# Two attention layers on eight cores: norms by VectorE, weight splits by GpSimd, values one key tile at a time

**Profiler page.** One profiled execution on the slowest core, in us unless ns is written; L12 is line 12 of the kernel. 1 busy time (PEld: TensorE's weight loads), 2 busy tenths in 40 slices (PEclk: granted clock), 3 DMA queues, 4 the chain that ended last, 5 costly groups with the idle time before them and its releaser, 6 DMA issues.

```text
span 657.3 us, 9353 instructions; the slowest of 8 cores (647.8 to 657.3 us)
## 1 busy us (share of the span) xinstructions
PE 562.9 (86%) x3511; PEld 414.2 (63%) x3511; DVE 368.9 (56%) x503; ACT 229.6 (35%) x440; POOL 188.3 (29%) x161
## 2 busy tenths in 40 slices
PE   2779898799989999999999968898779999999643
PEld 2756666577666666655555558898645666767522
DVE  5664647255757655446977954374564454557402
ACT  3522321223111111156877706562102333352240
POOL 1535306103140200020001103561242665875210
PEclk9798989799999999969999988898857999999855
DMA  8365424433338874284874035969079491300001
GB/s 253 124 204 140 185 55 171 123 133 97 135 118 239 255 175 129 65 201 103 224 168 154 1 129 160 265 173 229 39 203 246 96 197 61 129 1 1 9 1 37
DMA packets 49360, 89.21 MB, mean 136 GB/s; under 512 B 4815, under 2 KB 25423, under 8 KB 45149
## 3 DMA queue, kind: packets, MB, share of 16 engines
q1 hardware_dynamic: 49309, 88.55, 48.3%
HBM read 60.58 MB, written 27.93 MB: 135 GB/s over the span
## 4 chain that ended last, share of the span: by engine, by line
PE 53%; DVE 9%; DMA 7%; ACT 5%; POOL 3%; issue 3%; SPq 1%; POOLq 0%; ACTq 0%; DVEq 0%
PE ctx_acc L763 16%; PE att_pair L1283 10%; PE att_outs L1239 10%; DMA ffn_raw<-w2T 3%; PE att_pair L1157 3%; POOL ffn_w_lo L1442 2%; PE ctx_tops L715 2%; ACT att_probs L1082 2%; PE recur_z L2013 2%; DMA att_k_stack<-k_lo 2%; PE out_acc L1347 1%; DVE att_fold L586 1%; PE ffn_y L1557 1%; DMA ffn_raw<-w1T 1%; PE att_sum_ps L1246 1%
## 5 line engine op out<-in xcount | busy, mean ns | idle before, releaser
L1082 ACT ACTIVATE att_probs<-att_pair 128x540 f32<-128x540 f32 x192 | 106.4, 624 | 80.7 <-PE att_pair L1283 78.2
L1283 PE MATMUL att_pair<-att_q_stack,att_k_stack 97*128 97x270 f32 (+2 forms) x512 | 92.3, 315 | 6.6 <-ACT att_probs L1082 5.3
L1283 PEld LDWEIGHTS att_pair<-att_q_stack,att_k_stack 97*128 97x128 f32 (+2 forms) x512 | 73.3, 199 | 32.8 <-ACT att_probs L1082 24.8
L1239 PE MATMUL att_outs<-att_probs,att_v 128*32 128x270 f32 (+1 forms) x768 | 74.8, 415 | 0.0
L1100 POOL TENSOR_TENSOR att_sums<-att_sums,att_probs 128x540 f32<-128x540 f32 x46 | 62.8, 1364 | 22.6 <-ACT att_probs L1082 18.8
L1100 DVE TENSOR_TENSOR att_sums<-att_sums,att_probs 128x1080 f32<-128x1080 f32 x46 | 59.6, 1295 | 15.2 <-ACT att_probs L1082 13.5
L1131 DVE TENSOR_TENSOR kept_x<-kept_x,att_pair 128x540 f32<-128x540 f32 x60 | 43.0, 717 | 33.5 <-PE att_pair L1157 31.7
L763 PE MATMUL ctx_acc<-ctx_w_hi,ctx_x_hi 128*128 128x512 f32 x128 | 57.3, 448 | 0.0
L1001 POOL MEMSET att_k_stack<- 1x2048 f32 (+1 forms) x14 | 25.2, 1801 | 110.0 <-DMA k_lo<-ctx_out_lo 60.6
L763 PE MATMUL ctx_acc<-ctx_x_hi,ctx_w_hi 128*128 128x512 f32 x128 | 54.0, 422 | 1.0 <-DVE ctx_out_lo L571 0.7
L586 DVE TENSOR_TENSOR ctx_fold<-ctx_fold,ctx_tops 128x1080 f32<-128x1080 f32 x30 | 38.3, 1278 | 26.2 <-PE ctx_tops L715 25.1
(11 more groups left out here) (247 smaller groups left out, 1005.7 us busy)
## 6 DMA issues: line engine op xcount, KB each, us to landing
k_lo<-ctx_out_lo SPq DMA_DIRECT2D x32, 256.0 KB, 2.3
v<-ctx_out_rows SPq DMA_DIRECT2D x32, 256.0 KB, 2.7
att_k_stack<-k_hi SPq DMA_DIRECT2D x32, 256.0 KB, 5.9
att_v<-v SPq DMA_DIRECT2D x8, 1024.0 KB, 11.5
att_k_stack<-k_hi SPq DMA_DIRECT2D x16, 512.0 KB, 10.0
ctx_x_in<-ctx SPq DMA_DIRECT2D x4, 1024.0 KB, 7.2
k_hi<-ctx_out_hi SPq DMA_DIRECT2D x16, 256.0 KB, 2.1
att_k_stack<-k_lo SPq DMA_DIRECT2D x16, 256.0 KB, 6.0
```

The lines of the kernel that those rows point to most:

```text
L1082: act.activation(out, ring[X % len(ring)].rearrange("p (n t) -> p n t", n=2)[:, :, 0:TQ], ACT.Exp, scale=layer.scale).then_inc(self.probs_ ...
L1239: ins = pe.matmul(self.outs[h * HD:(h + 1) * HD, 0:TQ], self.v_sb[:, n % 2, kt, h * HD:(h + 1) * HD], new[:, h * TQ:(h + 1) * TQ], start=( ...
L1283: ins = pe.matmul(ring[X % len(ring)][:, h % 2 * TB:h % 2 * TB + TQ], k_st[s][0:rows, u * P:(u + 1) * P], q_st[s][0:rows, h, :], start=(s ...
```

**Timings so far.**

- time, median of 3 runs: 659.5 us (659.14 to 662.63)
- profiled execution: its time, its span: 659.14 us, 657.3 us (slowest core; the others from 647.8)
- TensorE busy: 562.9 us, 86% of the span
- VectorE, ScalarE, GpSimd busy: 368.9, 229.6, 188.3 us
- DMA: 89.21 MB, mean 136 GB/s
- chain that ended last: TensorE 53%, VectorE 9%, DMA 7%, ScalarE 5%, GpSimd 3%

**Reference program.**

```python
def _L0_xattn_ref(q_x, kv_x, ...):        # 16 heads of 32; x (2, 1024, 512), context (2, 2048, 512)
    q = layernorm(q_x, ln_q_g, ln_q_b) @ Wq.T
    kv = layernorm(kv_x, ln_kv_g, ln_kv_b) @ Wkv.T
    ...
    attn = jax.nn.softmax(jnp.einsum('bhqd,bhkd->bhqk', q, k) * scale, axis=-1)
    out = jnp.einsum('bhqk,bhkd->bhqd', attn, v)
    x = q_x + out @ Wo.T + bo
    h = jax.nn.silu(x @ W1.T + b1)        # 512 -> 2048 -> 512
    return x + h @ W2.T + b2
def _L1_xattn_ref(builder_state, base_state, ...):   # 8 heads of 64, on the result of layer 0
    x = residual + _mha(_layernorm(x, g1, beta1), _layernorm(base_state, g1, beta1), ...)
    U = (_layernorm(x, g2, beta2) @ W_in.T + b_in) @ Bmat
    # s = silu(s @ A.T) + u_t over 1024 steps, state of 64
    return residual + ssm_out + mod
```

**Patch.** All four norms of a context block are done by VectorE, where GpSimd did the last two of blocks 2 to 4; the statistics of block 2, its load and a weight's low part are a group earlier, and the steps of layer 0's maxima (`tops_at`) are laid anew. In layer 0 `burst=1` puts the values of one key tile behind each unit's first pair of scores. GpSimd splits the projection's weights in the third block of layer 0's attention and the first piece of W1 in the fourth. In the feed-forward VectorE does half of the low parts of the later W2 pieces. One head's keys of layer 1 are asked for before the queries of layer 1, not behind them.

```diff
-        self.stats_at = {at((self.K0, b, 2)): b + 1 for b in range(1, KB)}
+        self.stats_at = {at((self.K0, b, 1 if b == 1 else 2)): b + 1 for b in range(1, KB)}
...
-        self.load_at = {3: 2, at((self.V0, 1, 3)): 3, at((self.V0, 2, 3)): 4}
+        self.load_at = {2: 2, at((self.V0, 1, 3)): 3, at((self.V0, 2, 3)): 4}
...
-        self.low_at = {at((self.K0, 1, 1)): self.V0, at((self.V0, 2, 3)): self.K1, at((self.V0, 4, 3)): self.V1}
+        self.low_at = {at((self.K0, 1, 0)): self.V0, at((self.V0, 2, 3)): self.K1, at((self.V0, 4, 3)): self.V1}
...
-                places += [j] * (1 + j % 2)
-        kinds = [kind for kind, _, _ in self.steps]
-        self.tops_at, place = {}, iter(places)
-        for k, kind in enumerate(kinds):
-            if kind != "row":
-                j = next(place)
+                places += [j] * (1 + j % 2 if n == self.K1 else 2)
+        self.tops_at = {}
+        for k, j in zip(range(len(self.steps)), places):
             self.tops_at.setdefault(j, []).append(k)
...
     def gpsimd(self, pool, before=None):          # Context
-            if b > 1:
-                pool.wait_ge(self.rstd_done, b + 1)
-                for t in range(tiles // 2, tiles):
-                    pool.tensor_scalar(self.x_in[:, t, :], self.x_in[:, t, :], self.mv[:, t, 0:1], self.rstd[:, t:t + 1],
-                                       ALU.subtract, ALU.mult).then_inc(self.norm_done, 1)
...
         def norm(b):
-            for t in range(tiles if b < 2 else tiles // 2):
+            for t in range(tiles):
...
 LAYER0 = Layer(...
-               pe_units=((9, 13), (11, 13, 14, 15)), lag=2, ahead=0, burst=2,
+               pe_units=((9, 13), (11, 13, 14, 15)), lag=2, ahead=0, burst=1,
...
-        self.LATE_UNIT = self.LOW_UNIT - 3
+        self.LATE_UNIT = self.NORM_UNIT + 1
...
     def load_first_values(self, sp):
+        self.load_keys(sp, range(self.EARLY, self.EARLY + 1))
         self.load_values(sp, 0)
...
     def load_second(self, sp):
         sp.wait_ge(self.q_stored, 32)
         self.load_queries(sp, 1)
-        self.load_keys(sp, range(self.EARLY, self.EARLY + 1))
...
     def gpsimd(self, pool, before=None):          # Attention
-                if not self.layer.sums_by_vector and u in self.POOLED[n]:
-                    self.add_up(pool, n, u)
+                if not self.layer.sums_by_vector:
+                    if u in self.POOLED[n]:
+                        self.add_up(pool, n, u)
+                    continue
+                if n == KC - 2 and u == self.LATE_UNIT:
+                    for stage in self.late:
+                        stage.split(pool)
+                if n == KC - 1 and u == self.LATE_UNIT and before is None:
+                    self.following.split_first(pool)
...
     def vector(self, dve, before=None):           # Attention
-                if n == KC - 1 and u == self.LATE_UNIT:
+                if n == KC - 1 and u == self.LATE_UNIT and not self.layer.sums_by_vector:
                     for stage in self.late:
                         stage.split(dve)
...
-            if n == KC - 1 and before is None and self.following is not None:
-                self.following.split_first(dve)
...
-    def low(self, eng, q):
+    def low(self, eng, q, parts=range(KC)):
-        for k in range(KC):
+        for k in parts:
...
     def gpsimd(self, pool, before=None):          # FeedForward
-            self.low(pool, q)
+            self.low(pool, q, (0, 1) if q > 1 else range(KC))
...
     def vector(self, dve, before=None):           # FeedForward
-            if f in self.split_at and self.split_at[f] % 2 == 0:
-                self.low(dve, self.split_at[f])
+            if f in self.split_at:
+                q = self.split_at[f]
+                self.low(dve, q, (2, 3) if q % 2 else range(KC))
```

More of the change, by code:

```diff
@@ L271, in __init__ @@
             else:
-                places += [j] * (1 + j % 2)
-        kinds = [kind for kind, _, _ in self.steps]
-        self.tops_at, place = {}, iter(places)
-        for k, kind in enumerate(kinds):
-            if kind != "row":
-                j = next(place)
+                places += [j] * (1 + j % 2 if n == self.K1 else 2)
+        assert len(places) >= len(self.steps)
+        self.tops_at = {}
+        for k, j in zip(range(len(self.steps)), places):
             self.tops_at.setdefault(j, []).append(k)
```

**After the run.** Faster: a run takes 3.9% less time than it did.

| | before | after |
|---|---|---|
| time, median | 659.6 us (659.14 to 662.63) | 636.96 us (632.39 to 646.47) |
| ratio | | 0.961, 95% interval [0.954, 0.968] |
| profiled execution: time, span of the slowest core | 659.14, 657.3 us | 636.43, 634.6 us |
| median span of the eight cores | about 653.2 us | about 625.2 us |
| TensorE busy | 562.9 us, 86% | 563.8 us, 89% |

A forecast was written before the change was run, and what follows sets the result against it. TensorE was taken to bound the kernel nearly everywhere (86% busy), so only its waits pay. Five terms sum to 24 us; the likeliest time, a little short of that, was 637 us, with 629 to 647 us eight times in ten.

The forecast's parts named there:

- Context, forecast -6 us: Context: all four norms on VectorE end about 1.7 us sooner per block, first block's statistics start a group sooner; 6 us.
- Layer 0's attention, forecast -4 us: Layer 0's attention: spreading values feeds ScalarE, which idles 1.02 us, more evenly, less the cost of doubled changes; 4 us off.
- Projection, forecast -7 us: End of layer 0's attention: GpSimd's earlier splits remove the projection's 6.01 us wait and about 1 us of slow clock; 7 us.
- Feed-forward, forecast -2.5 us: Feed-forward: VectorE taking half of GpSimd's 5.38 us split in three of four pieces shortens the w2T chain; 2.5 us.
- Layer 1's attention, forecast -4.5 us: Layer 1's attention: the late key load starts before the queries, removing TensorE's 4.7 us wait; 4.5 us.
- The way in which the time could have ended slower: Layer 0's attention: doubled score-value changes cost 0.5 us in each of 64 units, 32 us; near 671 us.

The follow-up runs named there:

- the tables alone: Kernel before with only the context's tables changed (first block's statistics, load and low weight a group earlier, maxima's steps laid anew): 650.75 us, ratio 0.986.
- the values in pairs: Changed kernel with layer 0's values of two key tiles in every second unit again (burst=2): 633.45 us, ratio to before 0.961.
- a run whose feed-forward was the same: Changed kernel with only layer 0's attention values put back to two key tiles in every second unit (burst=2): 633.45 us, ratio to before 0.961.

**Why the time was met and the steps were not.**

The forecast was 637 us and the time is 636.96 us, but that they meet is luck. Three of the forecast's five terms missed, one by a factor of three while two gave nothing. The median span fell by 28 us where the terms added up to 24; the slowest core, which makes the time, gained only 22.7 us, as a long stretch at the low clock held it up. The kernel is faster mainly because TensorE stands still less in the context, whose norms VectorE now does alone: 19.1 us of the 28 are there, 13.1 of them with the norms alone changed.

- **Context, forecast -6 us, measured -19.1.** The mechanism was right: GpSimd's two norms end behind VectorE's, and TensorE's waits for them fell from 9.5 us to less than half a microsecond. The term was mis-sized, in three ways. First, it had the norms end 1.7 us sooner per block, as if VectorE's two norms took another 1.38 us each time; but those 1.38 us were measured beside GpSimd's norms. Alone, VectorE does all four in 1.92 us, where the group of both engines took 4.46 us, so that they end 2.5 us sooner, and with the norms alone changed 8.1 us of the waits went. Second, it left out the clock: behind the three waits (2.8 to 3.6 us each) TensorE ran at half speed, 17 us in all on one core by three windows at a granted clock of 0.50 to 0.53, and 13.7 to 17 us on the eight. With products that nothing reads put into the waits, and no work sooner, these windows had the full clock and the context ended 6.5 us sooner. Third, it gave nothing for the new places of the maxima, where a wait of 2.9 us went. 9.1 + 2.9 + 6.5 = 18.5 of 19.1 us. The norms alone gave 13.1 us, the tables alone 7.8. The Trainium skill (TensorE: Matmul & The Clock Gate, HAM oscillation — how this bites in real kernels) says that waits between stretches of matmuls can throw the engine back to the low clock, so that the next stretch starts cold; the trace agrees, here with norms and not loads as the cause. It does not come every time: with the tables alone changed, six of eight cores kept the full clock behind the second of these waits, still 2.77 us long on the core that was read.
- **Layer 0's attention, forecast -4 us, measured +0.9.** The forecast had the values of one key tile feed ScalarE more evenly, less some cost of more changes between score and value matmuls. The direction was right and the size was not. With the splits put back on VectorE the stage took 87.6 us, against 89.9 us in the kernel before, both on cores at the full clock throughout: 2.3 us, as TensorE's idle time fell by 5.1 us and its busy time grew by 2.8 us. (The medians, 87.6 and 92.8 us, differ by more because the median core before had 8.2 us of the stage at the low clock.) What failed besides is that the splits by GpSimd were given no cost in this stage: GpSimd's subtractions of the projection's weights fall beside VectorE's sums, one sum then takes 2.26 us instead of 1.33, VectorE falls behind, and ScalarE at last stands for 2.6 us. With the values in pairs these splits made the stage 1.6 us longer at full clock (91.5 us against 89.9), with one key tile some 2 us. At equal clock the two steps nearly cancel, so that what is left of the +0.9 us is the low clock: 2.3 to 26 us of the stage by core, where it was 0 to 12 us before. A part of it lies behind that stall on six cores, a part at the start of the stage, whose cause is open. The Trainium skill (SBUF — State Buffer, SBUF: two separate sides) says that VectorE and GpSimd share a pair of ports, that one operation holds it to its end while the other stands, and that a VectorE operation with two inputs in SBUF is such a holder against a GpSimd operation that reads SBUF. The trace agrees in the main: both are of that kind, and each subtraction of GpSimd too took 9.15/4 = 2.29 us, where the same operation took 1.34 us in the feed-forward before. Strictly one behind the other, a sum and a subtraction would take 1.33 + 1.34 = 2.67 us, so that a part of each ran beside the other.
- **Projection, forecast -7 us, measured -7.0.** The wait of 6.01 us for the last normalized block is gone. But no gain in time is shown for the move of the splits as a whole: with the splits back on VectorE the projection took 5.3 us more and the attention 6.1 us less (some 2 us of it at equal clock), and the kernel 634.3 us, ratio to before 0.960 [0.957, 0.962] against 0.961 [0.954, 0.968].
- **Feed-forward, forecast -2.5 us, measured +0.2.** The forecast took 2.5 us off a chain of 8 us through the loads and splits of W2, as if that chain set the end. No gain is seen: the stage's median was 56.9 us, and 58.3 us in a run whose feed-forward was the same. The half of the low parts given to VectorE stands in VectorE's order ahead of the low part of the hidden values, waits there for ScalarE, and makes TensorE wait 0.8 to 2.7 us, a wait that the kernel before didn't have and that vanished on all eight cores when GpSimd did them again.
- **Layer 1's attention, forecast -4.5 us, measured -3.2.** The wait for the keys, 4.7 us on the core that the forecast read, 3.7 to 4.9 us on the eight and 4.25 us at the median, is gone, and the stage is 3.2 us shorter; a wait of 0.8 us for VectorE's folds is new.
- **The slowest core.** The median span fell by 28 us and the slowest core's by 22.7. The forecast had nothing on this: the cores' spans spread more than before (619 to 635 us against 648 to 657), the slowest having 24 us at the low clock at the start of layer 0's attention. Why that stretch lasts 3 us on most cores, 14 and 24 on two and is missing on one was not tried and stays open.

The way in which the time could have ended slower, 0.5 us for each unit's changes between scores and values, did not show: the value matmuls' busy time grew by 6.5 us over 64 units, 0.1 us each, and at equal clock the stage was shorter.

**What to carry to other kernels.**

A short wait of TensorE can cost more than its own length, by the slow stretch behind it: look at the granted clock in the windows right behind each wait, and price both. To find out what the clock costs by itself, fill the wait with products that nothing reads. Before work is moved from VectorE to GpSimd, look at what VectorE does beside it, and do not take the price of an operation from a row in which the other engine was working too: here a sum of VectorE and a subtraction of GpSimd, each with both inputs in SBUF, took 1.7 times as long beside each other, and VectorE's norms got cheaper when GpSimd's went. An engine that falls behind passes the delay on through engines that wait in order. Before two orders of work are compared by a stage's length, compare their granted clock: in layer 0's attention it was worth up to 10 us between cores of one run. A sum that comes out right shows nothing of its terms.

**What the runs showed of the hardware.**

- Three waits of 2.8 to 3.6 us had the granted clock at half in 13.7 to 17 us behind them, on all eight cores; with 12 products of 128x512 in each wait it was 1.00. With the context's tables alone changed, the second of these waits, 2.77 us, had no low stretch behind it on six of eight cores.
- Two norms of 128x512 by VectorE took 1.38 us beside GpSimd's and four took 1.92 us without them; GpSimd's two took 4.4 us.
- GpSimd's subtraction of 128x512 took 1.34 us in the feed-forward and 2.29 us beside VectorE's sums of 128x1080, which took 1.28 to 1.33 us without it and 2.26 us beside it.
- Eight value matmuls in one go took 0.66 us and sixteen 1.12 us, so that the order of one key tile costs about 0.1 us more for each tile while both are at the full clock.
